# Query folding, chains of the last step and pair, attention scores and the last expert re-ordered in a fused layer kernel

### What is the reference?

```python
x = x + xattn(layernorm(x), ctx, ctx, mask, Wq, Wk, Wv, Wo)   # x (16,56,128), ctx (16,1500,128), 16 heads of 64
y = layernorm(x)
h = rmsnorm(y, ln1_w)
q, k = rope((h @ wq).reshape(B, S, 16, 8), repeat((h @ wk).reshape(B, S, 8, 8), 2))
attn = softmax(where(causal, q @ k.T / sqrt(8), min))
y = y + (attn @ v) @ wo
h = rmsnorm(y, ln2_w)
p = softmax(h @ router_w); weights = top 2 of 8, normalised
moe = sum_e ((silu(h @ w_gate[e]) * (h @ w_up[e]) * weights[e]) @ w_down[e])   # M = 448
out = x + y + moe
```

### Which lines change?

- The third group of queries is folded, taken and split ahead of the first score, or right behind the first chunks, where it came after the third chunk. The first values of sequence 0 are split in another order on ScalarE.
- In the step before the last one the units without a score are 8, 15 and 17, as in the odd steps, where they were the last three; in odd steps unit 9 is replaced by 15. In the last step the exponentials and inversions come earlier, two weight splits and the copy of `expert_sel` later.
- The attention scores of a pair are formed in one go with 64 rows of `rot` and 8 heads for each matmul, where it was two goes with 32 rows and 4 heads. `k_heads` has twice the columns, and the product with the causal bias takes 128 rows for 56. The two goes were in two units, the one is in the first of them.
- The last pair's places among the expert steps move by one to three steps.
- The product of the last expert goes to `hT` by itself, is turned back by itself and added last; the sum of the others of that half is turned back and added ahead of it, in the last step.
- GpSimd's part in the self attention comes at the end of a unit, where it came at the start.

```diff
-NO_SCORES = ((21, 22, 23), (8, 9, 17))
+NO_SCORES = ((21, 22, 23), (8, 15, 17))
...
-    free = NO_SCORES[b % 2]
+    free = NO_SCORES[1 if b == B - 2 else b % 2]
...
-EXP_OWN, INVERT_OWN, NORMALISE_OWN = (1, 4, 7), (3, 6, 9), (4, 7, 10)
+EXP_OWN, INVERT_OWN, NORMALISE_OWN = (1, 4, 6), (3, 6, 8), (4, 7, 9)
+EXP_LAST, INVERT_LAST = (0, 2, 4), (1, 3, 5)
...
-QUERIES_AT = {2: 2, 5: 3}
+QUERIES_AT, QUERIES_SPLIT_AT = {5: 3}, {1: 2, 5: 3}
...
-VALUES_AT, KEYS_AT, ATTEND_AT, TAKE_ATT_AT, TURN_ATT_AT, WEIGH_AT = 2, 3, (8, 9), (10, 12), (13, 15), 17
+VALUES_AT, KEYS_AT, ATTEND_AT, TAKE_ATT_AT, TURN_ATT_AT, WEIGH_AT = 2, 3, 8, (10, 12), (13, 15), 17
...
-SPLIT_0 = {(0, 0): 4, (0, 1): 5, (0, 2): 11, (1, 0): 13, (1, 1): 16, (1, 2): 18}
-
-PROJECT_L, ROOTS_L, TURN_ROWS_L, QK_L, VALUES_L, ATTEND_L, TAKE_ATT_L, EXP_L, TURN_ATT_L = 0, (1, 2, 2, 3), 4, 5, 6, (8, 9), (9, 10), 11, (12, 13)
-WEIGH_L, OUT_L = 15, 17
-ROOTS_1, SCALE_1, TURN_1, LOGITS_1, EXP_1, RANK_1, PICK_1, TURN_GATES_1 = (19, 20, 21), 21, 23, 25, 26, (26, 27), 28, 30
-SPREAD_1 = 31
+SPLIT_0 = {(0, 0): 6, (0, 1): 8, (0, 2): 11, (1, 0): 13, (1, 1): 16, (1, 2): 18}
+SELECTION_AT = 22
+
+PROJECT_L, ROOTS_L, TURN_ROWS_L, QK_L, VALUES_L, ATTEND_L, TAKE_ATT_L, EXP_L, TURN_ATT_L = 0, (1, 2, 2, 3), 5, 6, 7, 10, (11, 12), 13, (15, 16)
+WEIGH_L, OUT_L = 18, 20
+ROOTS_1, SCALE_1, TURN_1, LOGITS_1, EXP_1, RANK_1, PICK_1, TURN_GATES_1 = (20, 21, 22), 22, 24, 26, 27, (27, 28), 29, 32
+SPREAD_1 = 33
 RESIDUE = (9, 36)
-TURN_BACK, ADD_BACK = 41, 42
+TURN_BACK, ADD_BACK = 43, 44
...
+        k_heads = kept("k_heads", [D, 2, HH, SQ])
+        causal = kept("causal", [128, HALF], BF16)
+        ident_b = kept("ident_b", [128, ROWS], BF16)
...
-            def attend(i, k):
-
-                if i == 0 and k == 0:
+            def attend(i):
+
+                if i == 0:
                     pe.wait_ge(s_cast, 3)
-                if k == 0:
-                    pe.wait_ge(s_kh, i + 1)
-                    pe.wait_ge(s_v_sb, i + 1)
-                    for c in range(2):
-                        nc.tensor.matmul(misc[c][0:ROWS, 0:HALF], ident_b[:], causal[:], start=True, stop=False)
-                else:
-                    pe.wait_ge(s_att_half, 2 * (i + 1))
+                pe.wait_ge(s_kh, i + 1)
+                pe.wait_ge(s_v_sb, i + 1)
+                for c in range(2):
+                    nc.tensor.matmul(misc[c][0:ROWS, 0:HALF], ident_b[:], causal[:], start=True, stop=False)
 
                 for two in range(2):
                     for c in range(2):
-                        rows = slice(GROUP * (2 * c + k), GROUP * (2 * c + k + 1))
-                        mm = nc.tensor.matmul(misc[c][ROW2 * two:ROW2 * two + SQ, HG * SQ * k:HG * SQ * (k + 1)],
-                                              batch(rot[rows, 1], two), k_heads[rows, two, :, :], start=False, stop=(k == 1))
+                        rows = slice(DH * c, DH * (c + 1))
+                        mm = nc.tensor.matmul(misc[c][ROW2 * two:ROW2 * two + SQ, 0:HALF], batch(rot[rows, 1], two),
+                                              k_heads[rows, two, :, :], start=False, stop=True)
                         if two == 1:
-                            mm.then_inc((s_att_half, s_att)[k], 1)
+                            mm.then_inc(s_att, 1)
...
             def turn_back(c):
 
-                pe.wait_ge(s_moeT, c + 1)
+
+                pe.wait_ge(*((s_moeT, 1), (s_sum, 2 * (E - 2)))[c])
                 pe.wait_ge(s_gc_sb, 2 * E)
                 for k in range(HPAIRS):
                     mm = nc.tensor.transpose(misc[c][0:ROWS, D * k:D * (k + 1)],
                                              moeT[:, 128 * (HPAIRS * c + k):128 * (HPAIRS * c + k) + ROWS], ident[:])
+                mm.then_inc(s_moe, 1)
+
+            def turn_last():
+
+                pe.wait_ge(s_moeT, 2)
+                pe.wait_ge(s_final, 1)
+                for k in range(HPAIRS):
+                    mm = nc.tensor.transpose(misc[0][0:ROWS, D * k:D * (k + 1)], hT[:, 128 * k:128 * k + ROWS], ident[:])
                 mm.then_inc(s_moe, 1)
...
-            for k in range(2):
+            for k in range(3):
                 fold_queries(0, k)
...
+                if n == STEPS + LAG_E - 1:
+                    turn_back(1)
                 if n >= LAG_E:
                     down(n - LAG_E)
-            turn_back(1)
+            turn_last()
...
-                    if b and u in EXP_OWN:
-                        exponentials(b, 4 + EXP_OWN.index(u))
+                    own = EXP_LAST if last else EXP_OWN
+                    if b and u in own:
+                        exponentials(b, 4 + own.index(u))
...
+                        if u == SELECTION_AT:
                             take_selection()
...
-            for k in range(2):
+            for k in range(3):
                 take_queries(0, k)
                 split_values(0, k)
-            split_values(0, 2)
+            split_values(0, V_PIECES - 1)
...
-                if i == 0:
-                    split_values(0, V_PIECES - 1)
...
-                if d in QUERIES_AT:
-                    split_queries(0, QUERIES_AT[d])
+                if d in QUERIES_SPLIT_AT:
+                    split_queries(0, QUERIES_SPLIT_AT[d])
...
+                if w == 2 * E - 1:
+
+                    dve.wait_ge(s_h_lo, 2)
+                    dve.wait_ge(s_logits, 2)
+                    last = hT[:].rearrange("p (b n) -> p b n", n=ROW2)[:, :, 0:SQ]
+                    nc.vector.tensor_tensor(last, own, gate, ALU.mult).then_inc(s_moeT, 1)
+                    return
...
-            def add_experts(c):
-
-                dve.wait_ge(s_res, c + 1)
-                dve.wait_ge(s_moe, c + 1)
+            def add_experts(c, bank, done):
+
                 rows = z[0:ROWS, HPAIRS * c:HPAIRS * (c + 1), :]
-                nc.vector.tensor_tensor(rows, misc[c][0:ROWS, :].rearrange("p (t n) -> p t n", n=D), rows, ALU.add) \
-                    .then_inc(s_final, 1)
+                nc.vector.tensor_tensor(rows, bank[0:ROWS, :].rearrange("p (t n) -> p t n", n=D), rows, ALU.add) \
+                    .then_inc(done, 1)
...
-                    add_experts(0)
+                    dve.wait_ge(s_res, 1)
+                    dve.wait_ge(s_moe, 1)
+                    add_experts(0, misc[0], s_final)
...
+                if n == STEPS + LAG_E:
+                    dve.wait_ge(s_res, 2)
+                    dve.wait_ge(s_moe, 2)
+                    add_experts(1, misc[1], s_most)
...
-            add_experts(1)
+            dve.wait_ge(s_most, 1)
+            dve.wait_ge(s_moe, 3)
+            add_experts(1, misc[0], s_final)
...
-                shape = [D, 2, HG, SQ]
+                shape = [D, 2, HH, SQ]
...
-                    if b >= 2:
-                        self_attention(b, u)
...
+                    if b >= 2:
+                        self_attention(b, u)
```

More of the change, by code:

```diff
@@ L118 @@
 ROOTS_0, SCALE_0, TURN_0, LOGITS_0, EXP_0, RANK_0, PICK_0, TURN_GATES_0 = (0, 1, 2, 4), 6, 8, 11, 13, (14, 15), 16, 19
-SPLIT_0 = {(0, 0): 4, (0, 1): 5, (0, 2): 11, (1, 0): 13, (1, 1): 16, (1, 2): 18}
-PROJECT_L, ROOTS_L, TURN_ROWS_L, QK_L, VALUES_L, ATTEND_L, TAKE_ATT_L, EXP_L, TURN_ATT_L = 0, (1, 2, 2, 3), 4, 5, 6, (8, 9), (9, 10), 11, (12, 13)
-WEIGH_L, OUT_L = 15, 17
-ROOTS_1, SCALE_1, TURN_1, LOGITS_1, EXP_1, RANK_1, PICK_1, TURN_GATES_1 = (19, 20, 21), 21, 23, 25, 26, (26, 27), 28, 30
-SPREAD_1 = 31
+SPLIT_0 = {(0, 0): 6, (0, 1): 8, (0, 2): 11, (1, 0): 13, (1, 1): 16, (1, 2): 18}
[4 more added lines that the diff above has]
+SPREAD_1 = 33
 RESIDUE = (9, 36)
-TURN_BACK, ADD_BACK = 41, 42
+TURN_BACK, ADD_BACK = 43, 44
 SPLIT_1 = {(2, 0): 6, (2, 1): 7, (2, 2): 8, (3, 0): 13, (3, 1): 14, (3, 2): 15}
 HH = HA // 2
-GROUP, HG = 32, 4
+GROUP = 32
 def xattn_ffn_kernel(nc: bass.Bass, t, out):
@@ L159, in xattn_ffn_kernel @@
         cos_t, sin_t = kept("cos_t", [D, ROWS]), kept("sin_t", [D, ROWS])
-        head_sel = kept("head_sel", [D, HG])
+        head_sel = kept("head_sel", [D, HH])
         v_sel = kept("v_sel", [2 * SQ, D])
@@ L169, in xattn_ffn_kernel @@
         rot = kept("rot", [D, 2, 2 * ROW2])
-        k_heads = kept("k_heads", [D, 2, HG, SQ])
-        causal = kept("causal", [SQ, HALF], BF16)
-        ident_b = kept("ident_b", [SQ, ROWS], BF16)
+        k_heads = kept("k_heads", [D, 2, HH, SQ])
+        causal = kept("causal", [128, HALF], BF16)
+        ident_b = kept("ident_b", [128, ROWS], BF16)
         v_heads = kept("v_heads", [2 * SQ, 2, HH // 2, 2 * GROUP])
@@ L307, in xattn_ffn_kernel @@
         s_qk, s_rope, s_v, s_v_sb = sem("s_qk"), sem("s_rope"), sem("s_v"), sem("s_v_sb")
-        s_kh, s_att_half = sem("s_kh"), sem("s_att_half")
+        s_kh = sem("s_kh")
         s_att, s_att_sub, s_att_exp = sem("s_att"), sem("s_att_sub"), sem("s_att_exp")
@@ L326, in xattn_ffn_kernel @@
         s_moeT, s_moe, s_res, s_final = sem("s_moeT"), sem("s_moe"), sem("s_res"), sem("s_final")
+        s_most = sem("s_most")
```

(28 more changed lines are left out.)

### Where does the old version spend its time?

The page is one execution under the profiler, slowest core; times in us unless marked ns, Lnnn a source line. Parts: engine busy times, 40 slices in busy tenths (PEclk is TensorE's granted clock), DMA queues, the critical chain, the costliest instruction groups (busy, mean ns, idle before and its releaser), DMA issues.

```text
span 883.2 us, 15640 instructions
## 1 busy us (share of the span) xinstructions
PE 854.7 (97%) x5384; PEld 744.6 (84%) x5384; DVE 618.0 (70%) x1722; ACT 563.3 (64%) x1095; POOL 573.4 (65%) x517
## 2 busy tenths in 40 slices
PE   5989999999999999999999999999999999999997
PEld 4778898888888898889898989898989877878896
DVE  5577676768676767776777777676767667568554
ACT  3456765767576756675666566656666587665753
POOL 3665575956685678657774877577748657446654
PEclk9999999999999999999999999999999999999999
DMA  7141213021312130212121212121211030300000
GB/s 242 61 142 39 87 46 105 27 97 36 106 28 88 36 114 28 78 46 101 41 69 56 90 43 71 58 84 53 62 62 46 34 118 35 125 2 1 0 12 11
DMA packets 26696, 56.91 MB, mean 64 GB/s; under 512 B 3458, under 2 KB 20650, under 8 KB 26618
## 3 DMA queue, kind: packets, MB, share of 16 engines
q1 hardware_dynamic: 26618, 55.91, 19.6%
HBM read 55.44 MB, written 0.46 MB: 63 GB/s over the span
## 4 chain that ended last, share of the span: by engine, by line
PE 89%; DVE 3%; POOL 3%; ACT 2%; issue 2%; DMA 1%; SPq 0%; DVEq 0%; POOLq 0%; ACTq 0%
PE pT L495 17%; PE scores L482 8%; PE outT L510 8%; PE outT L512 8%; PE outT L511 8%; PE scores L483 8%; PE scores L484 8%; PE misc L467 4%; PE misc L522 3%; PE pT L740 2%; PE scores L716 1%; POOL p_rows L1615 1%; PE pT L741 1%; PE pT L742 1%; PE scores L718 1%
## 5 line engine op out<-in xcount | busy, mean ns | idle before, releaser
L1203 DVE TENSOR_TENSOR p_lo<-pT,p_hi 125x512 fp32r<-125x512 f32 (+1 forms) x384 | 239.0, 622 | 173.1 <-ACT p_hi L873 170.9
L873 ACT CAST p_hi<-pT 125x512 fp32r<-125x512 f32 (+1 forms) x384 | 203.8, 532 | 211.9 <-PE pT L495 210.0
L1615 POOL TENSOR_SCALAR p_rows<-p_rows,inv 128x1500 f32<-128x1500 f32 x112 | 171.7, 1533 | 136.5 <-DVE inv L1198 133.3
L1184 DVE CUSTOM_DVE_ANT_0 p_rows<-scores,bias_rows 128x500 f32<-128x500 f32 x336 | 224.7, 669 | 9.1 <-PE scores L484 9.0
L495 PEld LDWEIGHTS pT<-ident,p_rows 128*125 128x125 f32 x1344 | 194.6, 187 | 29.5 <-DVE p_lo L1203 7.7
L495 PE MATMUL pT<-ident,p_rows 128*125 128x128 f32 x1344 | 213.9, 275 | 5.5 <-DVE p_lo L1203 2.9
L864 ACT ACTIVATE p_rows<-p_rows,min_all 128x1500 f32<-128x1500 f32 x112 | 174.1, 1554 | 13.9 <-DVE min_all L1193 13.8
L1608 POOL TENSOR_SCALAR bias_rows<-raw_mask 128x1500 bf16<-128x1500 uint8 x112 | 161.4, 1441 | 27.8 <-DVE xn L1145 11.9
L482 PE MATMUL scores<-kT_hi,q_hi 128*128 128x500 f32 x336 | 159.4, 474 | 4.4 <-DVE min_part L1184 1.6
L510 PE MATMUL outT<-p_hi,v_hi 125*128 125x512 f32 (+1 forms) x384 | 147.1, 383 | 0.1
L512 PE MATMUL outT<-p_hi,v_lo 125*128 125x512 f32 (+1 forms) x384 | 140.4, 366 | 0.0
(11 more groups left out here) (216 smaller groups left out, 1182.6 us busy)
## 6 DMA issues: line engine op xcount, KB each, us to landing
raw_mask<-in_mask SPq DMA_DIRECT2D x112, 187.5 KB, 2.4
raw_kT<-in_ctxT SPq DMA_DIRECT2D x16, 750.0 KB, 4.2
raw_v<-in_ctx SPq DMA_DIRECT2D x16, 750.0 KB
up_raw<-in_w_up SPq DMA_DIRECT2D x4, 896.0 KB, 5.3
down_raw<-in_w_down SPq DMA_DIRECT2D x4, 448.0 KB, 6.0
w_q<-in_wqT SPq DMA_DIRECT2D x2, 256.0 KB, 4.3
w_k<-in_wkT SPq DMA_DIRECT2D x2, 256.0 KB, 4.9
w_vo<-in_wvT SPq DMA_DIRECT2D x1, 512.0 KB, 5.0
```

Source lines behind the costliest of these rows:

```text
L873: nc.scalar.copy(p_hi[n % NP][:, 0:cols], pT[n % 2][0:KT, 0:cols]).then_inc(s_p_hi, 1)
L1184: nc.vector.tensor_tensor_reduce(out=p_rows[n % SLOTS][:, c * CH:(c + 1) * CH], in0=scores[g % 2][0:TR, 0:CH], in1=bias_rows[mask % MASKS] ...
L1203: nc.vector.tensor_tensor(p_lo[n % NP][:, 0:cols], pT[n % 2][0:KT, 0:cols], p_hi[n % NP][:, 0:cols], ALU.subtract).then_inc(s_p_lo, 1)
L1615: nc.gpsimd.tensor_scalar(p[:], p[:], inv[:, n:n + 1], 1.0, ALU.mult, ALU.mult).then_inc(s_p, 1)
```

### What were the times without the change?

| | |
|---|---|
| median of 3 runs | 887.86 us (886.37 to 888.37) |
| the profiled execution's own time | 885.24 us |
| its span in the trace | 883.2 us |
| TensorE busy (PE) | 854.7 us, 97% |
| weight load (PEld) | 744.6 us, 84% |
| VectorE (DVE) | 618.0 us, 70% |
| GpSimd (POOL) | 573.4 us, 65% |
| ScalarE (ACT) | 563.3 us, 64% |
| TensorE's share of the chain of waits that ended last | 89% |

### Did it help?

The edit saved 1.6% of the run time.

The kernel takes 873.11 us (872.30 to 873.99) where the kernel before, run beside it, takes 887.27 us: a ratio of 0.984, 95% interval 0.9823 to 0.9857, 14.2 us less. The forecast was 8.8 us less.

What follows compares the result with a forecast made beforehand. TensorE, busy 97% of the span, was taken to set the time. The terms 1.5 + 1.6 + 2 + 4 - 0.3 gave 8.8 us gained, so 879.0 us, with a range of 874.5 to 884.0 us.

Steps and rivals of the forecast that it cites:

- the longer product of the keys: GpSimd's product for the keys doubles, in slack; at the last pair it is longer while the wait gets one more step.
- Attention scores: Two bursts become one with twice the columns; one entry and one gap fall away, 0.2 us for eight pairs, 1.6 us.
- the two 64-row halves overlap: Opposite case: halves run one after another, 0.75 us more per pair; with new waits about 895 us; slower had chance 0.03.
- Start: Before the first score, the third group's folding, eight matmuls, fills TensorE's 1.50 us idle gap: 1.5 us gained.
- Last step: Idle times of 1.22 us behind ScalarE's weight splits and 1.32 us behind its selection copy: 2 of 2.5 us gained.
- Last pair: The 1.55 us wait for the keys, some 1.5 us of slow matmuls behind it and smaller waits go: 4 us gained.
- Tail: One DVE addition of 0.62 us leaves the end, but the new turning back waits for the addition before: 0.3 us lost.

### Why was the prediction wrong?

The direction was right; the gain was 14.2 us instead of 8.8, and 873.11 us lies 1.4 us below the range. The largest cause of the gain was not in the sum at all: four small operations stood ahead of a normalisation in GpSimd's queue, and their going was worth 4.4 us. Of the terms that were counted, two were too small and two too large.

- **The largest single cause, left out.** Nothing was counted for the middle of the even steps. There GpSimd ran four small operations of the self attention's root, 1.13 us together, ahead of the normalisation that TensorE waited for; the wait of 0.37 us and the restart behind it cost 0.63 us in each of seven steps, 4.4 us. Moving the self attention to the end of GpSimd's unit took this away alone (47.10 to 46.47 us for an even step; 877.12 us against 883.02), and moving the last exponential, inversion and normalisation a unit or two earlier did it alone too (46.47 us again; 880.22 against 883.02). The list of TensorE's waits before showed it as 2.5 us in seven waits behind the normalised rows; the prediction looked at GpSimd for the longer product of the keys alone, which it put down to slack, and not at who shares its queue.
- **Attention scores, too small.** 0.2 us were counted for a pair, for one entry and one gap. Two bursts of 0.60 us became one of 0.98 us, the gaps around them went too, and six odd steps got 0.48 us shorter, 2.9 us. Run alone it gives the same, 0.49 us a step. That the two 64-row halves overlap was right: in the trace the burst is twice four matmuls, and the four start 0.007 us apart. The longer product on GpSimd, taken for slack, was none at the last pair: with this part alone the wait for the keys there grew from 1.55 to 2.3 us.
- **Start, right in kind.** 1.5 us of idle time were counted. Over four traces of each start the new one is 2.1 us shorter, 1.6 us between the shortest of each; alone it gained 0.4 to 3.3 us. The 3.3 us of the two profiles is more because matmuls in the trace before stayed slow until 28 us.
- **Last step, too large.** 2 us were counted from two waits of 1.22 and 1.32 us. They did shrink, to 0.29 and 0.40 us, but the earlier exponential put a wait of 0.65 us ahead of the fourth turning of weights and smaller ones behind it, and the last step is 0.5 us shorter. Another 0.8 us came in the step before it (1.44 us less the 0.63 us of the first point), where scores now fill its last units: the wait of 0.63 us with which the last step began is gone. Neither was run alone; both are read from the two traces.
- **Last pair, too large.** 4 us were counted: 1.55 us of waiting for the keys, 1.5 us of slow matmuls behind it, and smaller waits. In the profiles 0.8 us came, up to the place where the new turning back begins. The slow matmuls are gone, but the waits were moved and not removed: from the experts' start to their last step TensorE idled 3.2 us before and 3.2 us after. The wait for the keys fell to 0.58 us and two of 0.63 and 0.56 us went, but the attention's exponentials now fall on the steps in which ScalarE splits weights (new waits of 0.84 and 0.64 us), and a wait for the gates grew from 0.47 to 0.99 us. With the splits four steps later the two new waits went, 2.0 us were gained, and 1.3 us of it was lost to the next chain. Where the other 0.7 us of the slow stretch's 1.5 us went is not shown. Nor does the slow stretch come in each execution. With the old places put back into the kernel after, the experts took 1.1 us more, with a slow stretch of 1.45 us in them; in the kernel with GpSimd's order alone changed, so with the old places, and no slow stretch, they took 119.4 us up to their last step, less than the 120.1 us of the kernel after.
- **Tail, right.** A loss of 0.3 us was forecast; the turning back delays the last product by 0.9 us and the end then comes 0.62 us sooner, 0.3 us lost.

In the two profiles the terms add up to 12.5 us. The rest of the 14.2 us lies in executions that were not traced: the profiled execution of the kernel before, 885.24 us, was faster than the four timed beside the kernel after, 886.37 to 888.37 us. What made them slower is not shown; they fit with longer slow stretches, of which the trace of the kernel after shows none behind its first 16 us. Timed 25 times beside the runs of single parts, the kernel before took 883.02 us (881.77 to 886.59): the ten executions with a mean granted clock of 0.999 took 881.8 to 883.7 us, the three at 0.995 or less 884.7 to 886.6 us. By these numbers the change is worth less than 14.2 us where no stretch is slow: the lowest times of the two kernels, 881.77 and 872.30 us, not run beside each other, are 9.5 us apart. That this is near the forecast of 8.8 us is luck, since what was left out or too small and what was too large nearly cancel.

### What carries over to other kernels?

When an engine's queue mixes the work of two chains, look at each of the bottleneck's waits, however short, and multiply it by its count: 0.4 us seven times, with its restart, was the largest term here, and one changed place in the queue took it away. A chain moved to a later step takes its load to that step; before counting its old wait as won, list what the other engines do there and which chain is next in line. A stretch that runs slow in one trace is not a property of the kernel until a second trace of the same program shows it.

### What did the runs show of the hardware?

The same idle time did and did not bring a slow stretch. TensorE waited 1.55 us for the keys in the kernel before and 1.56 us with GpSimd's order changed alone. The windows of 9 us around that wait, first of the kernel before and then of the other (the engines' busy time, then TensorE's granted clock, DMA share and GB/s):

```profile
773.00:782.00 9.00, 7.46 (x38) 5.56 (x39) 6.10 (x9) 3.06 (x6) 3.72 (x3) 0.81 0.01 2
```

```profile
766.00:775.00 9.00, 7.44 (x46) 5.47 (x45) 7.58 (x11) 3.75 (x8) 4.99 (x5) 1.00 0.01 3
```

In the first the matmuls behind the wait start 0.37 us apart, 0.20 us later on: the two levels of the clock, 1.2 and 2.4 GHz. Of the eight traces five have such a stretch behind the wait for the keys, after waits of 1.55 to 2.35 us; of two with a wait of 1.56 us one has it and one has not, and the two with 0.58 and 0.59 us have none. At the start of the kernel before the rows run at the lower pace too (0.62 us for a score, 0.39 us later), while the granted clock of the window from 0 to 22 us reads 1.00, and so does that from 22 to 46 us: there only the durations tell. With the chain on ScalarE and VectorE alone changed, the folding ran fast and the pace fell after it, behind an idle time of 3.21 us and the first three scores; there the window from 22 to 26 us reads 0.60.

The addition that the new turning back waits for took 1.12 us with GpSimd at work beside it, and 0.63 us elsewhere (781.38 in the kernel after). The Trainium skill, "SBUF — State Buffer", section "SBUF: two separate sides", says that a VectorE operation with two inputs in SBUF and a GpSimd operation that reads SBUF take one port in turn, the second waiting for the first. The trace agrees in direction: the addition ends 0.48 us after GpSimd's last operation there.

ScalarE's load of a table ahead of the silu in the last pair took 1.28 us. The Trainium skill, "ScalarE: Activation LUTs", section "What ACT_TABLE_LOAD costs", gives about 1283 ns, and the trace agrees. The silu behind the load ended the wait of 0.84 us, but the load does not make the wait by itself: with the weight splits four steps later a load of 1.28 us stands there too, and the wait is gone.
